# State weighing, impulse response and Toeplitz loads of an S4 layer rearranged, and the first chunk's routes taken out of the joint step

**Profiler page.** The page is one execution under the profiler, slowest core; times in us unless marked ns, Lnnn a source line. Parts: engine busy times, 40 slices in busy tenths (PEclk is TensorE's granted clock), DMA queues, the critical chain, the costliest instruction groups (busy, mean ns, idle before and its releaser), DMA issues.

```text
span 429.7 us, 9219 instructions
## 1 busy us (share of the span) xinstructions
PE 284.2 (66%) x2810; PEld 250.7 (58%) x2810; DVE 222.1 (52%) x833; ACT 173.3 (40%) x360; POOL 174.1 (41%) x231
## 2 busy tenths in 40 slices
PE   1935647369766658675274499987897888788400
PEld 1935636367445546455174499986887777777400
DVE  7999939961277555654363031343424343343436
ACT  1583815996485344534231122432233322333100
POOL 2792000008005546646436400354556465464600
PEclk9975968859898897688559699989999999899855
DMA  6740177997000101101102222132222323222179
GB/s 171 263 203 2 48 198 205 288 307 193 0 2 31 39 32 51 38 31 48 35 19 69 63 64 51 31 78 64 74 65 68 79 71 83 54 74 67 34 273 313
DMA packets 54577, 41.67 MB, mean 97 GB/s; under 512 B 6248, under 2 KB 50941, under 8 KB 54033
## 3 DMA queue, kind: packets, MB, share of 16 engines
q1 hardware_dynamic: 47552, 29.77, 24.6%
q0 software_dynamic: 4544, 8.47, 6.2%
q10 hardware_dynamic: 2448, 3.03, 2.1%
HBM read 29.14 MB, written 13.02 MB: 98 GB/s over the span
## 4 chain that ended last, share of the span: by engine, by line
PE 30%; DVE 22%; another core or an unknown queue 14%; issue 12%; ACT 11%; DVEq 4%; DMA 3%; SPq 1%; POOLq 0%; POOL 0%; ACTq 0%
PE bank L1568 4%; PE bank L1579 4%; PE bank L1484 3%; PE bank L1465 3%; ACT x_sb L1092 3%; DVE u L704 2%; PE bank L1413 2%; DVEq L950 2%; PE bank L1546 2%; ACT s_bd L1104 2%; ACT v L1050 2%; PE bank L1289 2%; DVE stats L655 1%; PE bank L1301 1%
## 5 line engine op out<-in xcount | busy, mean ns | idle before, releaser
L594 POOL DMA_INDIRECT y_dram<-area,ybi x78 | 77.5, 993 | 89.5 <-DVE area L971 67.3
L588 POOL DMA_INDIRECT xs_dram<-area x64 | 62.9, 983 | 69.7 <-issue 41.7
L951 DVE COPY v<-v 128x512 f32 x84 | 37.4, 445 | 31.4 <-issue 31.4
L1568 PE MATMUL bank<-xn,v 128*128 128x128 f32 x320 | 44.6, 282 | 5.7 <-DVE v L951 3.3
L1579 PE MATMUL bank<-v,xn 128*128 128x128 f32 x312 | 43.6, 284 | 6.1 <-ACT xn L1230 6.0
L1568 PEld LDWEIGHTS bank<-xn,v 128*128 128x128 f32 x320 | 39.1, 192 | 8.9 <-DVE v L951 3.9
L1579 PEld LDWEIGHTS bank<-v,xn 128*128 128x128 f32 x312 | 39.3, 198 | 8.1 <-DVE area L971 7.4
L1230 ACT ACTIVATE xn<-bank 128x512 f32<-128x512 f32 x40 | 24.2, 605 | 40.4 <-remote 21.2
L970 DVE COPY ybi<-area 128x2 uint32<-128x2 uint32 x39 | 6.9, 178 | 54.9 <-remote 31.9
L1225 ACT COPY xn<-bank 128x256 f32<-128x256 f32 x41 | 15.2, 373 | 40.9 <-PE bank L1559 19.5
L1413 PE MATMUL bank<-wT,v 128*128 128x128 f32 x64 | 13.7, 382 | 20.9 <-DVE v L782 16.8
(11 more groups left out here) (296 smaller groups left out, 644.0 us busy)
## 6 DMA issues: line engine op xcount, KB each, us to landing
area<-kp_dram SPq DMA_DIRECT2D x12, 512.0 KB, 7.2
area<-xs_dram SPq DMA_DIRECT2D x84, 65.0 KB
x_sb<-in_L_attn_x SPq DMA_DIRECT2D x4, 512.0 KB, 8.3
area<-ab_dram SPq DMA_DIRECT2D x2, 1024.0 KB, 6.1
xn<-ab_dram SPq DMA_DIRECT2D x2, 1024.0 KB, 11.1
xn<-kp_dram SPq DMA_DIRECT2D x4, 512.0 KB, 6.9
area<-y_dram SPq DMA_DIRECT2D x4, 512.0 KB, 8.2
area<-y_dram ACTq DMA_DIRECT2D x4, 512.0 KB, 8.5
```

The lines of the kernel that those rows point to most:

```text
L588: pool.indirect_dma_start(out=xs_dram.ap(), out_offset=bass.IndirectOffsetOnAxis(ap=pos[:, k, i:i + 1], axis=0), in_=hx[:, i, k, :], in_of ...
L594: pool.indirect_dma_start(out=y_dram.ap(), out_offset=bass.IndirectOffsetOnAxis(ap=ybi[:, z:z + 1].bitcast(U32), axis=0), in_=yb[:, z, :], ...
L951: v.tensor_copy(wc[:, z % STEP], v1_flat.rearrange("p (w m) -> p w m", w=2)[:, :, bass.ds(r, HID)]).then_inc(wc_ready, 1)
L1568: last = mm(bank[2 + p % 2][:, HID * j + P * c:HID * j + P * c + P], wc[:, (2 * p + j) % STEP, 1, P * c:P * c + P], xsT[:, p % 3, P * j:P ...
```

**Starting point.**

| what | before |
|---|---|
| median of three runs | 430.5 us |
| profiled execution, its own time | 431.45 us |
| its span | 429.7 us |
| busy: TensorE matmuls | 284.2 us (66%) |
| busy: VectorE | 222.1 us (52%) |
| busy: GpSimd | 174.1 us (41%) |
| busy: ScalarE | 173.3 us (40%) |
| DMA read from and written to HBM | 29.14 MB, 13.02 MB |
| mean granted TensorE clock | 0.844 |

**Reference program.**

```python
x_in = x @ in_W.T + in_b
...
k = 2.0 * jnp.einsum('hn,hnl->hl', Ceff, K).real
...
y = jnp.fft.irfft(u_f * k_f, n=n)[..., :Lseq]
y = y + u * D_skip[:, None]
y = jax.nn.gelu(y, approximate=False)
z = jnp.einsum('oh,bhl->bol', glu_W, y) + glu_b[None, :, None]
a, g = jnp.split(z, 2, axis=1)
y = a * jax.nn.sigmoid(g)
...
gates = jax.nn.softmax(xf @ router_w, axis=-1)
top_v, top_i = jax.lax.top_k(gates, TOP_K)
```

**Modification.** The states are weighed group by group as they are read out of PSUM (the scan then runs over weighed states), in place of plain evictions before the scan and a weighing in two halves within and after it; the state copies take both sequences in one instruction. The impulse response is computed transposed, with the 128x128 table as the stationary operand and two coefficient columns moving, and the skip term is added by one more matmul. It is stored as rows of 32 channels, so that a Toeplitz load has rows of 16 KB or 8 KB (before: 512 bytes); the quarter that is all zero is set by GpSimd and not loaded, and the matmuls read a channel's Toeplitz matrix with a step of 32 elements. ScalarE and TensorE take the work of groups 2 and 3, the norms and the Toeplitz products in another order. In the GLU, the gating product of the second chunk is put into the first chunk's norm, and the first chunk's routes are chosen ahead of the second chunk's norm.

```diff
+    HALF_P = P // 2
...
-        hank = [h_.rearrange("p (h t) -> p h t", h=HG)
+        hank = [h_.rearrange("p (t h) -> p t h", h=HG)
...
+        def state_copy(k, r, lo, hi):
 
             m, e = k // 2, k % 2
-            return (s_bd[64 * e + 32 * r:64 * e + 32 * r + 32, m::2, e, NC * b + lo + 1:NC * b + hi + 1],
-                    mul1[32 * k:32 * k + 32, r, :, NC * b + lo:NC * b + hi])
+            dst = s_bd[64 * e + 32 * r:64 * e + 32 * r + 32, m::2, e, :].rearrange("p x (b c) -> p x b c", b=B)
+            src = st[32 * k:32 * k + 32, r].rearrange("p x (b c) -> p x b c", b=B)
+            return dst[:, :, :, lo + 1:hi + 1], src[:, :, :, lo:hi]
 
...
-            sp.wait_ge(dskip_zero, 1)
-            for b in range(4):
-                sp.dma_start(dskip[32 * b:32 * b + 8, :], d_skip.rearrange("(g b r) -> b r g", g=NG, b=4)[b],
-                             allow_slow_non_contiguous=True).then_inc(dskip_in, 16)
+            sp.wait_ge(const_ready, 1)
+            sp.dma_start(dskip, d_skip.rearrange("(o h) -> o h", o=1)).then_inc(dskip_in, 16)
+            sp.wait_ge(xinit_ready, 1)
+            sp.dma_start(bass.AP(kp_dram, HALF_P * HG, [[HG, HALF_P - 1], [2 * P * HG, NG], [1, HG]]),
...
                 sp.wait_ge(kp_out[g], 16)
-                for b in range(4):
-                    src = bass.AP(kp_dram, (g * P + 32 * b) * 256, [[1, P], [256, 8], [1, P]])
-                    sp.dma_start(hank[g][:, 8 * b:8 * b + 8, :], src).then_inc(hank_in[g], 16)
-
-            sp.wait_ge(xinit_ready, 1)
+                src = (2 * P * g + HALF_P) * HG
+                sp.dma_start(hank[g][HALF_P:P].rearrange("p t h -> p (t h)"),
+                             bass.AP(kp_dram, src, [[HG, HALF_P], [1, P * HG]])).then_inc(hank_in[g], 16)
+                sp.dma_start(hank[g][0:HALF_P, HALF_P:P].rearrange("p t h -> p (t h)"),
+                             bass.AP(kp_dram, src, [[HG, HALF_P], [1, HALF_P * HG]])).then_inc(hank_in[g], 16)
+
             sp.dma_start(xs_dram.ap()[NULL * P:NROW, :], xinit[:]).then_inc(pads_out, 16)
 
             sp.wait_ge(b_ps, NG)
             sp.wait_ge(v2_ps, 16)
             sp.dma_start(w1_sb[:, 0:E], w1.rearrange("e p m -> p e m")).then_inc(ew_in, 16)
             sp.dma_start(w1_sb[:, E:EA], w1s.rearrange("e p m -> p e m")).then_inc(ew_in, 16)
...
+                if g == 0:
+                    pool.wait_ge(v1_dve, 4)
+                elif g == 1:
+                    pool.wait_ge(mag_ready, NG)
+                    pool.wait_ge(abb_used, NG)
+                else:
+                    pool.wait_ge(v1_dve, 2 * NG)
+                g_.memset(hank[g][0:HALF_P, 0:HALF_P], 0.0).then_inc(quad_zero, 1)
...
-            link(v.tensor_copy(st[:, :, 24:32, :], bank[3][:].rearrange("p (r x c) -> p r x c", r=2, x=8)))
-            v.engine_nop().then_inc(st_dve, 1)
-            dve.wait_ge(st_act, NG - 1)
+            def weigh_states(g):
+
+                dve.wait_ge(b_ps, g + 1)
+                x_ = slice(8 * g, 8 * g + 8)
+                shape = [P, 2, 8, NT]
+                own = bank[g][:].rearrange("p (r x c) -> p r x c", r=2, x=8)
+                cross = rnd[:, 512 * (g % 2):512 * (g % 2) + 512].rearrange("p (r x c) -> p r x c", r=2, x=8)
+                v.tensor_tensor(st[:, :, x_], lw[:, 1:3, x_].unsqueeze(3).broadcast_to(shape), own, ALU.mult)
+                link(v.tensor_tensor(cross, lw[:, 5, x_].unsqueeze(1).unsqueeze(3).broadcast_to(shape), own[:, ::-1], ALU.mult))
+                v.tensor_tensor(st[:, :, x_], st[:, :, x_], cross, ALU.add).then_inc(st_dve, 1)
+
+            for g in range(NG):
+                weigh_states(g)
+            dve.wait_ge(st_dve, NG)
             sv = st[:].rearrange("p r x (b j) -> p r x b j", b=B)
...
                 if j == HALF - 1:
-                    for b in range(B):
-                        weigh_states(v, link, b, 0, HALF).then_inc(mul_ready, 1)
-
-            for b in range(B):
-                link(weigh_states(v, link, b, HALF, NC - 1))
-                v.engine_nop().then_inc(mul_ready, 1)
+                    v.engine_nop().then_inc(mul_ready, 1)
+            v.engine_nop().then_inc(mul_ready, 1)
             dve.wait_ge(sbd_zero, 1)
-            for b in range(B):
-                for k in (1, 3):
-                    for r in range(2):
-                        dst, src = state_copy(k, r, b, HALF, NC - 1)
-                        last = v.tensor_copy(dst, src)
+            for k in (1, 3):
+                for r in range(2):
+                    dst, src = state_copy(k, r, HALF, NC - 1)
+                    last = v.tensor_copy(dst, src)
             last.then_inc(sbd_dve, 1)
...
+                if c == 0:
+                    glu(1)
...
+            def first_routes():
+
+                kr = slice(0, TILES)
+                dve.wait_ge(r_ps, 1)
+                v.tensor_tensor(lg, bank[1][:, 0:TILES * E].rearrange("p (i e) -> p i e", e=E),
...
+                v.drain()
+                v.tensor_tensor(less[:], best[:, :, 1], best[:, :, 0], ALU.subtract)
+                v.tensor_tensor(lgm, lg, over_experts(best[:, :, 0]), ALU.subtract).then_inc(lg_ready, 1)
...
+                v.drain()
+                v.tensor_tensor(seen[:, :, 1:TILES + 1].rearrange("p e i -> p i e"), oh[:, 0], oh[:, 1], ALU.add)
+                v.drain()
+                v.tensor_tensor_scan(upto.rearrange("p e i -> p (e i)"), first.rearrange("p e i -> p (e i)"),
+                                     seen.rearrange("p e i -> p (e i)"), 0.0, ALU.mult, ALU.add)
+                v.drain()
...
+                v.drain()
+                v.tensor_tensor(hx[:, kr, 1, D + 1], hx[:, kr, 0, D + 1], e2[:], ALU.mult).then_inc(pos_ready, 1)
+
             def add_shared(u_, at):
...
+                if i < CH and i != 1:
                     glu(i)
-                chunk_step(i, i - 1, i - 3)
+                if i == 1:
+                    first_routes()
+                    chunk_step(1, -1, -1)
+                else:
+                    chunk_step(i, i - 1, i - 3)
...
-                link(a.copy(ksb[:, g, 127:255], bank[7][:, 0:P]))
-                a.activation(ksb[:, g, 127:128], bank[7][:, 0:1], ACT.Identity,
-                             bias=dskip[:, g:g + 1]).then_inc(k_ready, 1)
+                a.copy(ksb[:, HG * g:HG * g + HG], bank[7][:, HG * g:HG * g + HG]).then_inc(k_ready, 1)
...
-            act.wait_ge(ksb_zero, 1)
             evict_k(0)
             evict_v2(1)
             sines(3)
-            evict_states(2)
...
-
-            def add_norm(lo, hi):
-                for i in range(lo, hi):
-                    last = a.activation(x_sb[:, i, :], x_sb[:, i, :], ACT.Identity, bias=nmr[:, i:i + 1],
-                                        scale=rs1p[:, i:i + 1])
-                return last
-
             act.wait_ge(scaled, 1)
             add_norm(0, 14)
+            evict_v2(2)
+            add_norm(14, 18)
+            evict_k(2)
+            evict_v2(3)
+            evict_k(3)
+
+            def copy_states(ks, lo, hi):
+                for k in ks:
+                    for r in range(2):
+                        dst, src = state_copy(k, r, lo, hi)
+                        last = a.copy(dst, src)
+                return last
+
             act.wait_ge(sbd_zero, 1)
-            for b in range(B):
-                act.wait_ge(mul_ready, b + 1)
-                for k in range(4):
-                    for r in range(2):
-                        dst, src = state_copy(k, r, b, 0, HALF)
-                        a.copy(dst, src)
-            add_norm(14, 28)
-            for b in range(B):
-                act.wait_ge(mul_ready, B + b + 1)
-                for k in (0, 2):
-                    for r in range(2):
-                        dst, src = state_copy(k, r, b, HALF, NC - 1)
-                        last = a.copy(dst, src)
-            last.then_inc(sbd_act, 1)
+            act.wait_ge(mul_ready, 1)
+            copy_states(range(4), 0, HALF)
+            add_norm(18, 28)
+            act.wait_ge(mul_ready, 2)
+            copy_states((0, 2), HALF, NC - 1).then_inc(sbd_act, 1)
             add_norm(28, NT).then_inc(x0_ready, 1)
...
-                for i in range(4):
-                    for b in range(4):
-                        p = PG * g + 4 * b + i
-                        last = mm(bank[7][32 * b:32 * b + 8, 0:P], cbig[:, p, :], v2[:, p, :],
-                                  start=(i == 0), stop=(i == 3), skip_group_check=True)
+                mm(bank[7][:, HG * g:HG * g + HG], ident[0:1, :], dskip[:, HG * g:HG * g + HG], start=True, stop=False,
+                   skip_group_check=True)
+                for i in range(PG):
+                    last = mm(bank[7][:, HG * g + 2 * i:HG * g + 2 * i + 2], v2[:, PG * g + i, :], cpair[:, PG * g + i, :],
+                              start=False, stop=(i == PG - 1), skip_group_check=True)
...
                 impulse(g)
-            states(2)
-            states(3)
```

(145 more changed lines are left out.)

24 lines of the change are left out of this document (2 added, 22 removed).

**Outcome.** Run time went up by 2.7%.

The kernel became slower: 440.3 us (median of ten runs, 437.27 to 443.72) against 430.59 us for the kernel before (ten runs, 426.07 to 437.14). The ratio is 1.0274, 95% interval 1.0222 to 1.0325. Some executions of a kernel fall in a slower state, and the ratios compare the fast ones alone, so they are not the quotients of the medians.

A forecast was written before the change was run, and what follows sets the result against it. The prediction took VectorE's scan to set the end of the stretch before the first state read; ending 4 us sooner, it brings 2 to 4 us there, with the second GLU norm about 1 us later: 427.5 us, range 420 to 434.

The forecast's parts named there:

- the strongest case on the other side: Toeplitz reads with a 32-element step twice as slow, time about 434 us; slower by over 2% got 0.08.
- The impulse response takes about 4 us instead of 1.1: Impulse response on TensorE: 128x128 tables loaded as weights, an estimated 4 us instead of 1.1, four times.
- ScalarE holds the end: Before the first state read: ScalarE's copies start only behind the last impulse's eviction and end near 92 to 94.
- the fourth load lands near 89: Last Toeplitz load: the last impulse stands behind ScalarE's norms and two table evictions, so it lands near 89 us.
- 2 to 4 us ahead of 95.65: First state read: 2 to 4 us gained before it, as not all 4 us from the scan arrive.
- Twice as slow a read with the step: Toeplitz columns: 3 us more per two groups would push the last impulse and load behind the old 95.65.
- The scan starts near 67.5 and ends near 87.5: VectorE: last products some 2 us later, weighing to about 67.5, then 20 us unbroken scan, ending near 87.5 instead of 91.5.
- The second chunk's norm moves 1 us later: GLU: the second chunk's norm, which ended at 131.62, moves behind the first chunk's routes, about 1 us later.
- GpSimd's scatters wait for later chunks anyway: GLU: the first chunk's routes come about 3.5 us sooner, but GpSimd's scatters wait for later chunks anyway.

**Why the prediction was wrong.**

I forecast 427.5 us, slightly faster, with 434 as the strongest case on the other side. The kernel took 440.3 us, 1.0274 times as long (1.0222 to 1.0325).

**The main cause is the new Toeplitz part.** With impulse response, store, loads and reads put back, and weighing, order and GLU kept as changed, the kernel took 419.0 us, 0.9958 times the kernel before (0.9883 to 1.0034) instead of 1.0274, and the first state read (the product that adds what earlier tiles left, with which the stretch ends) moved from 109.8 us to 94.9 (95.65 before the change). The 14.1 us come apart in two steps: with a narrow impulse response and neighbouring elements read, the state read came at 102.8; with one load over 128 partitions for each group besides, at 96.0. The part has three costs:

- *Tables loaded as weights.* In the impulse response 32 loads of 128 columns took the place of 32 of 8 columns: 3.7 to 6.2 us a group instead of 1.06, four times on the chain of waits. With the two columns stationary again and nothing else changed, a group took 1.06 us in the two that end the stretch, the state read came 5.9 us sooner, at 103.8, and the kernel took 434.8 us (ratio 1.0188, 1.0070 to 1.0307). The page "TensorE: Matmul & The Clock Gate" of the Trainium skill, section "LDWEIGHTS (loading the stationary operand)", states that the time of a weight load goes by the columns of the stationary operand; the trace agrees in direction only, with 32 loads of 8 columns in 0.80 us and of 128 columns in 3.65 at a granted clock of 1.00 (2.4 GHz): 16 times the columns, 4.6 times the time.
- *Toeplitz matrices read with a step of 32 elements.* A group of products took 5.4 to 5.7 us at a granted clock of 0.75 as at 1.00; with neighbouring elements read, 2.0 us at 1.00 and 3.6 at 0.50 (1.2 GHz). That edit alone moved the state read by 2.5 us, to 107.2, and gave 434.6 us (ratio 1.0159, 1.0071 to 1.0248).
- *Loads over 64 partitions.* With both of these edits the state read still came at 102.8, behind the fourth load, that of the last channel group. One load of 2 MB over 128 partitions in place of 1.5 MB in two loads over 64 moved the state read to 96.0, and that kernel took 0.9922 of the time before (0.9878 to 0.9965). No run had a single load over 64 partitions, so the number of transfers is not ruled out. The page "SBUF — State Buffer" of the Trainium skill, section "Door 1: The DMA port swizzle", states that partitions 0 to 63, or 64 to 127, reach only 8 of SBUF's 16 DMA ports, which halves the rate; the trace agrees, with 162 to 179 GB/s against 266 to 305.

The costs don't add up: either of the first two edits alone, and both together, ended at a state read of 102.8 to 107.2, since the late fourth load held the last group in each. By time neither alone can be told from the whole change: the intervals overlap. All these state reads are of one execution each.

**Step by step.**

1. *The impulse response takes about 4 us instead of 1.1.* The mechanism was right, the size too small: 5.3 us on average, a third more. The row that I took it from, 16 loads in 2.21 us, makes 4.4 for 32, and it had a granted clock of 0.78 where three of the four stretches had 0.58 to 0.64.
2. *ScalarE holds the end: its copies start behind the last impulse response and end near 92 to 94, the fourth load lands near 89.* This is the step that failed. I listed TensorE's new terms and never laid them end to end. From the third impulse response on, TensorE had 5.6, 5.6 (a Toeplitz group that the new order puts between), 2, a wait for evictions, 6.2, and then the load; the fourth load was issued at 94.6 and the last group started at 104.2, which put the state read at 109.8 and not 2 to 4 us ahead of 95.65. ScalarE's copies ended at 103.7, and in no run were they the last wait: with the Toeplitz part put back they ended at 88.6, and the state read waited until 94.9 for the load and the group behind it.
3. *Twice as slow a read with the step would cost 3 us per two groups: 434 us.* I named it and left it at a small chance. It came true, and worse (2.9 times at full clock). The 3 us were too small by the kernel before as well: 2.3 to 3.3 us a group there, so twice as slow is 5 to 6 us for two. No row of the kernel before had a moving operand with such a step, so the trace could not settle it; that was a reason for a higher price.
4. *The loads.* "Lands near 89" has no term for their rate. A quarter of the bytes is left out, and the lower rate more than ate that: 9.2 us for 1.5 MB, where one load of 2 MB over all partitions took 7.4. I didn't look at the partitions.
5. *The scan starts near 67.5 and ends near 87.5.* Close: 69.3 and 89.2, though the last products ahead of it came 4.8 us later and not 2 (59.26 against 54.46). The weighing out of PSUM does free VectorE; with the Toeplitz part put back the scan was over at 86.3 instead of 91.5. It gains next to nothing there, as the last Toeplitz group waited 4.8 us for its load, until 91.8.
6. *The second chunk's norm moves 1 us later, and GpSimd's scatters wait for later chunks anyway.* I put the GLU at nothing, and the traces, one of each kernel, show a gain. The norm ended 35.6 us after the first state read, 36.0 before, the first scatter of rows came 5.1 us sooner after it, and the last one 10.8 sooner (134.5 us instead of 145.3). So 10.8 of the 14.1 us were won back there, and 3.0 lost again behind the last scatter, which makes the 6.4 us between the two profiled spans. This was luck for the forecast: it missed the state read by 16 to 18 us and the time by 12.8.

Still open: how much of the 10.8 us belongs to the first routes. With the GLU part put back the stretch to the last scatter took 140.1 us, which would give them about half, but that trace is of the longest of four runs, and its ratio of 1.0256 (1.0108 to 1.0404) shows no effect on the time in either direction.

**What to carry to other kernels.**

Before an operand changes sides in a matmul, price the weight loads by their columns, and before a tile changes its layout, price the product that reads it with the new step. Then lay the terms of the busiest chain end to end through the stage, the transfers with the partitions that they cover; a list of terms, each hidden behind something, hides nothing. Time freed on one engine is worth what the next wait leaves of it: here 5.2 us on VectorE became 0.7 because a load was due.

**What the runs showed of the hardware.**

- A product whose moving operand is read with a step of 32 f32 elements took about 88 ns an instruction (5.66 us for 64) at a granted clock of 1.00 (2.4 GHz) as well as at 0.75, so the clock was not its limit; reading neighbours it followed the clock (1.98 us for 76 at 1.00, 3.64 for 64 at 0.50, which is 1.2 GHz). The page "SBUF — State Buffer" of the Trainium skill, section "Door 1: The DMA port swizzle", also states that consecutive reads in one 16-byte line run at full rate and that each move to a new line costs; the trace fits it: at 128 bytes from one element to the next each lies in a line of its own. That this is the reason was not tested.
- TensorE stood still in the middle of the state products, with no wait that the profile names, while Toeplitz loads were in flight: 5.6 and 5.3 us in the kernel with the narrow impulse response and neighbouring reads, and 1.8 and 2.5 there with the loads held back. The gaps fall at fixed places, 128 matmul instructions (with their weight loads, 256) apart: after 76 and 204 of the 256 of two channel groups, also with the loads held back or over 128 partitions, and after 80 and 208 in the kernel before. In each of the two long gaps the profile shows one packet of 0.02 MB on a queue of the kind "instruction" (at 57 to 58 us and at 64 to 65). That TensorE's own instructions came late behind the data is the likeliest reading; no run changed that alone.
- A VectorE operation on 128x32 elements ran as long as a GpSimd memset beside it. In the timeline of the changed kernel:

```profile
46.71 0.17 DVE L733 TENSOR_SCALAR lw<-lw 128x32 f32<-128x32 f32 x1
46.77 1.85 POOL L554 MEMSET area<- 64x2048 f32 x1 [13.21 <-DVE v L361]
46.80 1.87 DVE L734 TENSOR_SCALAR lw<-lw 128x32 f32<-128x32 f32 x1
```

The same operation took 0.17 us in the kernel with one load over all partitions, where that memset is gone; so zeroing on GpSimd cost VectorE 1.7 us. Not every operation is lengthened: a VectorE product beside the next memset took its usual 2.36 us.
